# Cross-attention kernel: order of the low weight halves, the gates' products, the slot squares and the preparation

## The chip, the cores and the metric

The kernel runs on the 8 cores of one Trainium2 chip. Each core computes one of the 8 samples with its own copy of the same program; the cores exchange nothing. The metric is the device time of the slowest core in microseconds (us), the median of three runs. A core has TensorE (PE) for matrix products, VectorE (DVE), ScalarE (ACT), GpSimd (POOL), and a queue of DMA issues on SyncE (SP); ACT issues some DMAs too. Each engine works through its own list in order, and they wait for one another by semaphores.

## The reference, cut to what matters

Per sample, x is 64 slots of 256 numbers, and the context P is 1601 rows of 256. Three blocks follow one another, each on a layer-normed x and added to it: cross-attention with a GRU in three iterations, a self-attention with 16 heads, and a mixture of 8 experts. The change lies in the first.

```python
Pn = rmsnorm(P, input_norm_w)
k_proj, v_proj = Pn @ Wk.T, Pn @ Wv.T
for _ in range(3):
    q_proj = rmsnorm(slots, slot_norm_w) @ Wq.T
    scores = einsum('bkd,bmd->bkm', q_proj, k_proj) * SCALE
    attn = softmax(scores, axis=-2)              # over the slots
    attn = attn / (sum(attn, axis=-1) + EPS)     # over the context rows
    updates = einsum('bkm,bmd->bkd', attn, v_proj)
    slots = gru_cell(updates, slots, wih, whh, bih, bhh)
```

## The kernel before, in words

The program is written engine by engine, with every wait by hand. The context is 13 tiles of 128 rows (`MT`), the last one a tail; the features are 2 chunks of 128 (`C`). A product that needs more than float16 is made from a high and a low float16 half of each operand: high by high, low by high (together `HIGH`), high by low (`LOW`). The high half is a copy to float16, the low half the difference to the original.

**Preparation (s = 0).** wq and wk are multiplied into one matrix A, which DVE scales by the slot norm weights `cols` and the input norm weights `iw_row` (L978). ACT makes its high half (L411), POOL its low half (L364), and the first query waits for both. PE turns the context tiles in pairs (`turn_context`, L647), ACT takes each pair's high half (`high_context`, L398), DVE its low half (`low_context`, L1141). ACT also squares each row with a sum (`square_rows`, L403), which gives 1/rms of the rows: DVE scales it (`row_scale`, L1150), POOL raises it to -1/2 (`row_norms`, L358). ACT's list is: rows 0 to 3 squared, high half of A, slot squares, three context pairs, and so on. ACT's DMA queue holds wqk, iw_row, cols in this order; SP's holds x, const, the context and the rest.

**An iteration.** ACT squares the slots (`square_state`, L426); PE makes the `HIGH` part of the query, sums the squares (`state_squares`, L653), makes the `LOW` part. DVE adds an epsilon (`state_scale_start`, L991), POOL makes the inverse root `hr` (L370), DVE spreads it on a diagonal (`state_scale_end`, L995), PE multiplies ones by that diagonal (`spread_scale`, L659) in the middle of the first half of the scores, behind tile `SPREAD_AT` = 4 of their `HIGH` part. ACT takes the result (`take_rb`), DVE and POOL multiply it by the row scales to `rr` (`both_norms` L1017 for tiles 0 to 7, L378 for 8 to 12).

**Softmax on DVE** runs in three parts (tiles 0 to 3, 4 to 7, 8 to 12): `read` (L1026) takes scores times rr out of PSUM, `peak` (L1031) the maximum, `shift_down` (L1036) subtracts it in SBUF, ACT takes the exponential (L467, L472), `total`, `invert`, `weigh` and `attend` (L1057) finish the weights, and each part's `attend` raises `a_done`. PE then sums the update (L730). In iteration 0 `row_rms` (L1007, L1008) stands between `shift_down(0)` and `read(last)`; `biases` (L1126 to L1131) stands before `row_scale(0)`.

**Gates.** DVE divides (L1097, L1098), PE turns the update, ACT and DVE make its halves `u16` (L483, L1100), PE multiplies them by the gate weights (`gates_of_update`): reset R, candidate NX, keep gate Z, in the order quoted below. ACT takes tanh of R (L486), of Z (L489) and of the candidate (L492), DVE makes g1 (L1106), cand (L1107), keep (L1109), zh (L1110), mix (L1112) and the new state (L1113, L1116, L1120).

**Work of the next block.** Its query and key weights `aqk` are split during iterations 1 and 2: ACT scales and rounds a quarter (`scale_weights`, L440 and L442), one before and one after the softmax's exponentials of an iteration, and POOL makes the low half (`low_weights`, L351), two quarters an iteration, right behind `rr` of that iteration. SP's load of expert 4 waits for all four (`aw_lo`), PE's projections too, and POOL's next work is the inverse root of the next layer norm (`ln_scale(1)`, L344).

```python
pe.wait_ge(u_hi, s + 1)
share(R, 0, HIGH, False)
share(NX, 2 * C, HIGH, False)
pe.wait_ge(u_lo, s + 1)
share(R, 0, LOW, True).then_inc(r_full, 1)
share(NX, 2 * C, LOW, True).then_inc(n_full, 1)
share(Z, C, PASSES, True).then_inc(z_full, 1)
```

Of the kernel before, what the change touches and what calls it, by code (L numbers as in the profile page):

```python
# [19 lines left out]
ALU = mybir.AluOpType  # L20
# [6 lines left out]
P = 128  # L27
WS = 64.0
# [9 lines left out]
def perceiver_program(nc, d, shapes):  # L38
# [15 lines left out]
    with ExitStack() as ctx:  # L54
# [68 lines left out]
        diag = sb("diag", [P, N])  # L123
# [49 lines left out]
        def over(words, dt=F32):  # L173
# [49 lines left out]
            h_ready h16_hi h16_lo hsq_done ms_full ms_read hr_ready diag_done rb_full rb_ready  # L223
# [12 lines left out]
         h_ready, h16_hi, h16_lo, hsq_done, ms_full, ms_read, hr_ready, diag_done, rb_full, rb_ready,  # L236
# [89 lines left out]
        def _(pool):  # L326
# [41 lines left out]
            for s in range(ITERS):  # L368
                pool.wait_ge(ms_read, s + 1)
                pool.tensor_tensor(hr[0:N], hms[0:N], minus_half[0:N, 0:1], ALU.pow).then_inc(hr_ready, 1)  # L370
                if s == 0:
                    row_norms(0)
                    row_norms(1)

                t0, t1 = parts[2]
                pool.wait_ge(rinv_ready, 2)
                pool.wait_ge(rb_ready, s + 1)
                pool.tensor_tensor(rr[:, t0:t1], rinv[:, t0:t1].unsqueeze(2).broadcast_to([P, t1 - t0, N]),  # L378
                                   rb[:].unsqueeze(1).broadcast_to([P, t1 - t0, N]), ALU.mult).then_inc(rr_late, 1)
                if s:  # L380
                    for k in range((s - 1) * C, s * C):
                        low_weights(k)
# [6 lines left out]
        def _(act):  # L389
            act.dma_start(at["wqk"], d["wqk"]).then_inc(in_wqk, 16)  # L390
            act.dma_start(iw_row[:], d["iw_row"].broadcast_to([P, D])).then_inc(in_iw, 16)
            act.dma_start(cols[:], d["cols"]).then_inc(in_cols, 16)
# [14 lines left out]
            act.wait_ge(in_X[0], 16)  # L407
            square_rows(0, TA // 2)
# [35 lines left out]
            for s in range(ITERS):  # L444
                square_state(s)
                if s == 0:
                    for g in range(EARLY):
                        high_context(g)
                high_query(s)
                if s == 0:  # L450
                    high_context(EARLY)
                    act.wait_ge(in_X[1], 16)
                    square_rows(TA // 2, TA)
                take_rb(s)
                if s == 0:
                    for g in range(EARLY + 1, len(pairs)):
                        high_context(g)
                    act.wait_ge(in_X[2], 32)
                    square_rows(TA, MT - ST)
                    high_ih(0)  # L460
                else:
                    scale_weights((s - 1) * C)

                for k in range(2):
                    t0, t1 = parts[k]
                    act.wait_ge(shifted, 2 * s + k + 1)
                    act.activation(e32[:, t0:t1], e32[:, t0:t1], ACT.Exp,  # L467
                                   scale=float(D) ** -0.5).then_inc(exp_done, 1)

# [109 lines left out]
        def _(pe):  # L579
# [76 lines left out]
            def spread_scale(s):  # L656

                pe.wait_ge(diag_done, s + 1)
                pe.matmul(RB, ones[0:N, :], diag[0:N], start=True, stop=True).then_inc(rb_full, 1)  # L659
# [43 lines left out]
            def gates_of_update(s):  # L703
                def share(out, g0, passes, last):
                    for g in range(C):
                        col = (g0 + g) * P
                        ins = split(out[:, g * N:(g + 1) * N], lambda a, c: wih16[:, a, c, col:col + P],
                                    lambda b, c: u16[:, b, c * N:(c + 1) * N], False, last and g == C - 1, passes)
                    return ins

                pe.wait_ge(u_hi, s + 1)
                share(R, 0, HIGH, False)
                share(NX, 2 * C, HIGH, False)
                pe.wait_ge(u_lo, s + 1)
                share(R, 0, LOW, True).then_inc(r_full, 1)
                share(NX, 2 * C, LOW, True).then_inc(n_full, 1)
                if s == 0:
                    gate_of_state(s, 1)
                share(Z, C, PASSES, True).then_inc(z_full, 1)
# [14 lines left out]
            for s in range(ITERS):  # L734
                if s == 0:
                    for g in range(EARLY):
                        turn_context(g)
                query(s, HIGH, h16_hi)
                state_squares(s)
# [200 lines left out]
        def _(dve):  # L940
# [34 lines left out]
            dve.wait_ge(iw_scaled, 1)  # L975
# [16 lines left out]

            def state_scale_end(s):
                dve.wait_ge(hr_ready, s + 1)
                dve.tensor_scalar(diag[0:N], ident[0:N, 0:N], hr[0:N], None, ALU.mult).then_inc(diag_done, 1)  # L995
# [24 lines left out]
            def softmax(s):  # L1020
# [47 lines left out]
                if s == 0:  # L1068
                    dve.wait_ge(ssq_eps, 2)
                    dve.wait_ge(rinv_ready, 2)  # L1070
                    row_rms()
                dve.wait_ge(sc_full, 2 * s + 2)
# [50 lines left out]
            def biases():  # L1123
# [7 lines left out]
                dve.tensor_scalar(iw_ws[:], cols[:, C:2 * C], WS, None, ALU.mult).then_inc(iw_scaled, 1)  # L1131
# [12 lines left out]
            def row_scale(k):  # L1144

                t0, t1 = halves[k]
                dve.wait_ge(ssq_act, k + 2)
# [4 lines left out]
            for s in range(ITERS):  # L1152
# [7 lines left out]
                state_scale_end(s)  # L1160
                if s == 0:
# [4 lines left out]
                    biases()  # L1166
                    row_scale(0)
                    for g in range(EARLY + 1, len(pairs)):
                        low_context(g)
                    both_norms(s)  # L1170
                    row_scale(1)
# [285 lines left out]
```

## Time and profile before

| | us |
|---|---|
| median of three runs (lowest, highest) | 135.9 (135.86, 136.73) |
| the profiled execution | 136.43 |
| its span on the slowest core, first to last instruction | 134.6 |
| spans of the 8 cores | 131.8 to 134.6 |
| busy on that core: PE / DVE / ACT / POOL | 114.6 / 75.9 / 51.7 / 23.2 |

The profiled execution's own time is 1.8 us over its span, and 0.5 us over the median. All rows below are of that one execution. A busy PE is not PE at its peak: over a hundred of its products (L591) multiply zeros to keep it occupied, and the others are pipelined. Each engine's rows give the start of an instruction, its duration, and in brackets how long the engine had been idle and what released it.

### The profile page before, as it was taken

What the parts mean: (1) busy time and instruction counts of PE and PEld (TensorE: products, weight loads), DVE (VectorE), ACT (ScalarE), POOL (GpSimd) and SP (SyncE); (2) the same over time, 40 slices, a digit from 0 to 9 for tenths busy, and PEclk for the clock granted to TensorE, in tenths of its full rate; (3) what the DMA queues carried; (4) which work ended last, traced back from release to release, by engine and by line L of the source; (5) the groups of instructions that cost most, each with busy time, mean ns of one, the idle gap of its engine ahead of it and who ended that gap; (6) DMA issues with size and microseconds to landing.
All of it is one profiled execution on the core that took longest, in us unless ns stands there. A gap on an engine that the chain in (4) does not pass through costs nothing.

```text
span 134.6 us, 3169 instructions; the slowest of 8 cores (131.8 to 134.6 us)
## 1 busy us (share of the span) xinstructions
PE 114.6 (85%) x1290; PEld 72.8 (54%) x1290; DVE 75.9 (56%) x248; ACT 51.7 (38%) x157; POOL 23.2 (17%) x31
## 2 busy tenths in 40 slices
PE   6697899989989879798798998109979999999993
PEld 2185687658949566494663494003637432454572
DVE  0135296999649972679727316998753386222320
ACT  3004776667126293362931035066151022222220
POOL 7010624600004706047060100000000100000000
PEclk9999999999999999999999999965899999999999
DMA  4689899998999999100004999996000000000000
GB/s 129 131 212 262 250 343 308 294 301 234 338 304 322 353 302 316 69 5 0 0 5 146 271 262 314 307 321 260 0 0 0 0 0 5 0 0 0 5 0 19
DMA packets 7756, 21.51 MB, mean 160 GB/s; under 512 B 957, under 2 KB 4799, under 8 KB 6335
## 3 DMA queue, kind: packets, MB, share of 16 engines
q1 hardware_dynamic: 7311, 20.66, 49.8%
q10 hardware_dynamic: 432, 0.66, 2.1%
q8 instruction: 10, 0.16, 0.5%
q14 instruction: 3, 0.02, 0.1%
HBM read 21.26 MB, written 0.07 MB: 158 GB/s over the span
## 4 chain that ended last, share of the span: by engine, by line
PE 36%; issue 25%; DVE 18%; ACT 9%; DMA 8%; POOL 1%; SPq 1%; POOLq 0%; DVEq 0%
PE bank L900 10%; DMA arena<-in_ctx_main 8%; PE bank L917 6%; PE bank L584 6%; ACT e L472 4%; PE bank L591 3%; DVE e L1036 3%; ACT aqk L403 2%; PE bank L908 2%; PE bank L647 2%; DVE e L1026 2%; PE bank L730 2%; DVE mx L1031 2%; PE bank L697 1%; DVE e L1057 1%
## 5 line engine op out<-in xcount | busy, mean ns | idle before, releaser
L591 PE MATMUL bank<-idle 128*128 128x512 f16 x101 | 29.7, 427 | 8.3 <-DVE arena L1283 6.5
L591 PEld LDWEIGHTS bank<-idle 128*128 128x128 f16 x101 | 10.0, 109 | 19.7 <-DVE arena L1283 7.3
L730 PE MATMUL bank<-arena,e 128*64 128x129 f32 x156 | 10.6, 278 | 2.9 <-DVE e L1057 2.2
L730 PEld LDWEIGHTS bank<-arena,e 128*64 128x64 f32 x156 | 8.4, 136 | 5.7 <-DVE e L1057 5.7
L351 POOL TENSOR_TENSOR aqk<-aqk 128x1024 f16<-128x1024 f32 x4 | 9.0, 2258 | 11.3 <-ACT aqk L442 11.3
L1363 DVE SCALAR_TENSOR_TENSOR arena<-arena,bank 128x256 f32<-128x256 f32 x8 | 3.4, 420 | 10.7 <-ACT arena L568 10.7
L568 ACT ACTIVATE arena<-bank 128x256 f32<-128x256 f32 x8 | 3.1, 384 | 15.4 <-PE bank L900 15.4
L584 PE MATMUL bank<-q,arena 128*128 128x64 f16 x234 | 7.9, 193 | 0.7 <-ACT q L430 0.7
L344 POOL TENSOR_TENSOR ln_r<-ln_var,minus_half 128x1 f32<-128x1 f32 x3 | 1.7, 558 | 39.4 <-DVE ln_var L959 39.4
L584 PEld LDWEIGHTS bank<-q,arena 128*128 128x128 f16 x234 | 7.2, 98 | 1.3 <-ACT q L430 1.0
L403 ACT ACTIVATE aqk<-arena 128x256 f16<-128x256 f32 x11 | 4.4, 405 | 8.6 <-DMA arena<-in_ctx_main 8.6
L900 PE MATMUL bank<-gu_early,arena 128*64 128x512 f32 x32 | 7.3, 597 | 0.0
L647 PE MATMUL bank<-const,arena 128*128 128x128 f32 x26 | 6.3, 408 | 0.9 <-DMA arena<-in_ctx_main 0.9
L584 PE MATMUL bank<-h,arena 128*128 128x64 f16 x108 | 5.4, 198 | 1.6 <-DVE h L1116 0.9
L647 PEld LDWEIGHTS bank<-const,arena 128*128 128x128 f32 x26 | 5.0, 218 | 2.2 <-DMA arena<-in_ctx_main 1.7
L1141 DVE TENSOR_TENSOR arena<-bank,arena 128x512 f16<-128x512 f32 (+1 forms) x7 | 4.4, 647 | 3.1 <-ACT arena L398 3.0
L584 PEld LDWEIGHTS bank<-h,arena 128*128 128x128 f16 x108 | 4.4, 101 | 3.0 <-DVE h L1116 1.9
L623 PE MATMUL bank<-arena 128*128 128x512 f32 (+1 forms) x16 | 5.6, 491 | 0.0
L472 ACT ACTIVATE e<-e,shift 128x64 f32<-128x64 f32 x15 | 5.0, 336 | 0.8 <-DVE shift L1083 0.8
L467 ACT ACTIVATE e<-e 128x256 f32<-128x256 f32 x6 | 2.5, 416 | 6.1 <-DVE e L1036 6.1
L370 POOL TENSOR_TENSOR hr<-hms,minus_half 64x1 f32<-64x1 f32 x3 | 1.6, 549 | 17.1 <-DVE hms L991 17.1
L1036 DVE TENSOR_TENSOR e<-e,mx 128x256 f32<-128x256 f32 x6 | 4.6, 760 | 0.0
(197 smaller groups left out, 224.7 us busy)
## 6 DMA issues: line engine op xcount, KB each, us to landing
gu_early<-in_gu SPq DMA_DIRECT2D x4, 1024.0 KB, 22.2
aqk<-in_aqk SPq DMA_DIRECT2D x1, 2048.0 KB, 16.2
dn_early<-in_dn SPq DMA_DIRECT2D x4, 512.0 KB, 22.7
aqk<-in_gu SPq DMA_DIRECT2D x2, 1024.0 KB, 9.5
arena<-in_gu SPq DMA_DIRECT2D x2, 1024.0 KB, 12.8
arena<-in_ctx_main SPq DMA_DIRECT2D x3, 512.0 KB, 11.0
av<-in_av SPq DMA_DIRECT2D x1, 1024.0 KB, 18.3
wo<-in_wo SPq DMA_DIRECT2D x1, 1024.0 KB, 19.1
```

The source lines that it names most:

```text
L351: pool.tensor_tensor(aqk16[:, w, 1, c], aqk32[:, w, c], aqk16[:, w, 0, c], ALU.subtract).then_inc(aw_lo, 1)
L403: ins = act.activation(junk[:, t].rearrange("p (c n) -> p c n", c=C), X[:, t, :, 0:P], ACT.Square, accum_out=ms[:, t:t + 1])
L472: ins = act.activation(e32[:, t], e32[:, t], ACT.Exp, scale=float(D) ** -0.5, bias=shift[:, t:t + 1], accum_out=sm[:, t:t + 1])
L584: ins = pe.matmul(out, stat(a, c), mov(b, c), start=(first and i == 0), stop=(last and i == len(todo) - 1))
L591: pe.matmul(bank[:, b, :], idle16[:, 0:P], idle16[:], start=True, stop=True)
L623: last = pe.matmul(out, wv[:, o, e * P:(e + 1) * P], wihT[:, o, g0:g1], start=(o == 0), stop=(o == C - 1))
L647: last = pe.transpose(XTP[g][:, c, (t - t0) * P:(t - t0 + 1) * P], X[:, t, c, 0:P], ident)
L730: last = pe.matmul(U[c * N:(c + 1) * N], e32[:, t], X[:, t, c], start=(t == 0), stop=(t == MT - 1))
L900: last = pe.matmul(UP[e % UPS][h * N:(h + 1) * N], x3T[:, c * N:(c + 1) * N], gu_of(e)[:, c, h].rearrange("p g n -> p (g n)"), start=(c == 0),
L917: last = pe.matmul(OUT[c * N:(c + 1) * N], hidT[:, e % 2, j, h * N:(h + 1) * N], dn_of(e)[:, f, c], start=(e == 0 and f == 0), stop=(e == ...
L1036: dve.tensor_tensor(e32[:, t0:t1], e32[:, t0:t1], bc(mx[:, t0:t1]), ALU.subtract).then_inc(shifted, 1)
L1141: dve.tensor_tensor(XT16[:, 1, :, t0 * P:t1 * P], XTP[g], XT16[:, 0, :, t0 * P:t1 * P], ALU.subtract).then_inc(XT_lo, 1)
```

## The change

Six edits, all within the cross-attention:

1. POOL waits for the last `attend` of the iteration (`a_done`, 3s + 3) before its two low weight halves.
2. The reset gate's `HIGH` and `LOW` products come first, then all those of the candidate, then Z as before.
3. In iterations 1 and 2 `state_squares` stands ahead of the query's `HIGH` part.
4. The diagonal is gone: PE multiplies `hr`, read as a 64x128 broadcast, by the identity, and waits for POOL's `hr_ready` instead of DVE.
5. ACT's queue loads cols first, then wqk and iw_row. `iw_ws` (a 128x2 scaling) moves out of `biases` to ahead of A. ACT makes the high half of A before any row squares; the row squares are spread between the context pairs, in smaller steps, and `row_scale` waits for the new counts.
6. `biases` moves behind `row_rms` in the softmax of iteration 0, `row_scale(1)` ahead of `both_norms`, and `high_ih(0)` behind ACT's first exponential.

```diff
@@ pool
                 if s:
+                    pool.wait_ge(a_done, 3 * s + 3)
                     for k in range((s - 1) * C, s * C):
                         low_weights(k)
@@ scalar
+            act.dma_start(cols[:], d["cols"]).then_inc(in_cols, 16)
             act.dma_start(at["wqk"], d["wqk"]).then_inc(in_wqk, 16)
             act.dma_start(iw_row[:], d["iw_row"].broadcast_to([P, D])).then_inc(in_iw, 16)
-            act.dma_start(cols[:], d["cols"]).then_inc(in_cols, 16)
-            act.wait_ge(in_X[0], 16)
-            square_rows(0, TA // 2)
             for c in range(C):
                 act.wait_ge(A_scaled, c + 1)
...
                 if s == 0:
-                    for g in range(EARLY):
-                        high_context(g)
+                    act.wait_ge(in_X[0], 16)
+                    high_context(0)
+                    square_rows(0, 2)
+                    high_context(1)
+                    square_rows(2, TA // 2)
+                    high_context(2)
                 high_query(s)
                 if s == 0:
+                    act.wait_ge(in_X[1], 16)
+                    square_rows(TA // 2, TA // 2 + 2)
                     high_context(EARLY)
-                    act.wait_ge(in_X[1], 16)
-                    square_rows(TA // 2, TA)
+                    square_rows(TA // 2 + 2, TA)
                 take_rb(s)
                 if s == 0:
+                    act.wait_ge(in_X[2], 32)
                     for g in range(EARLY + 1, len(pairs)):
                         high_context(g)
-                    act.wait_ge(in_X[2], 32)
-                    square_rows(TA, MT - ST)
-                    high_ih(0)
+                        t = TA + g - EARLY - 1
+                        square_rows(t, t + 1)
...
                     act.activation(e32[:, t0:t1], e32[:, t0:t1], ACT.Exp,
                                    scale=float(D) ** -0.5).then_inc(exp_done, 1)
+                    if s == 0 and k == 0:
+                        high_ih(0)
@@ tensor
-                pe.wait_ge(diag_done, s + 1)
-                pe.matmul(RB, ones[0:N, :], diag[0:N], start=True, stop=True).then_inc(rb_full, 1)
+                pe.wait_ge(hr_ready, s + 1)
+                pe.matmul(RB, hr[0:N].broadcast_to([N, P]), ident[0:N, 0:N], start=True, stop=True).then_inc(rb_full, 1)
...
                 share(R, 0, HIGH, False)
-                share(NX, 2 * C, HIGH, False)
                 pe.wait_ge(u_lo, s + 1)
                 share(R, 0, LOW, True).then_inc(r_full, 1)
-                share(NX, 2 * C, LOW, True).then_inc(n_full, 1)
+                share(NX, 2 * C, PASSES, True).then_inc(n_full, 1)
...
+                if s:
+                    state_squares(s)
                 query(s, HIGH, h16_hi)
-                state_squares(s)
+                if s == 0:
+                    state_squares(s)
                 query(s, LOW, h16_lo)
@@ vector
-            dve.wait_ge(iw_scaled, 1)
+            dve.tensor_scalar(iw_ws[:], cols[:, C:2 * C], WS, None, ALU.mult).then_inc(iw_scaled, 1)
+            dve.wait_ge(iw_scaled, 2)
...
-            def state_scale_end(s):
-                dve.wait_ge(hr_ready, s + 1)
-                dve.tensor_scalar(diag[0:N], ident[0:N, 0:N], hr[0:N], None, ALU.mult).then_inc(diag_done, 1)
...
                     row_rms()
+                    biases()
...
-                dve.wait_ge(ssq_act, k + 2)
+                dve.wait_ge(ssq_act, (4, 7)[k])
...
-                    biases()
                     row_scale(0)
                     for g in range(EARLY + 1, len(pairs)):
                         low_context(g)
+                    row_scale(1)
                     both_norms(s)
-                    row_scale(1)
```

## Rows read from the trace of the kernel before

**Rows 1.** View of the cores: span, mean granted TensorE clock.

```profile
core 2: 134.6 us, clock 0.975
```

**Rows 2.** Page, part 4: the chain that ended last, shares by engine.

```profile
PE 36%; issue 25%; DVE 18%; ACT 9%; DMA 8%; POOL 1%; SPq 1%; POOLq 0%; DVEq 0%
```

**Rows 3.** One line's instructions: ns min/median/max, first and last start, forms.

```profile
L1036 DVE TENSOR_TENSOR e<-e,mx x6: 407/416/1453, 25.7 to 62.0; 128x256 f32<-128x256 f32 x6
L1007 DVE TENSOR_TENSOR arena<-ms_eps,rinv x2: 165/433/701, 26.0 to 26.7; 128x12 f32<-128x12 f32 x2
```

**Rows 4.** Timeline, softmax of iteration 1: start us, us, engine, line, operation.

```profile
44.00 2.39 POOL L351 TENSOR_TENSOR aqk<-aqk 128x1024 f16<-128x1024 f32 x1 [0.80 <-ACT aqk L442]
45.22 1.45 DVE L1036 TENSOR_TENSOR e<-e,mx 128x256 f32<-128x256 f32 x1
46.70 0.42 ACT L467 ACTIVATE e<-e 128x256 f32<-128x256 f32 x1 [1.85 <-DVE e L1036]
```

**Rows 5.** Timeline, from the last attend to the new state of iteration 1.

```profile
49.60 0.49 DVE L1057 TENSOR_TENSOR e<-e,rw 128x320 f32<-128x320 f32 x1
50.12 1.06 ACT L442 ACTIVATE aqk<-aqk 128x1024 f16<-128x1024 f32 x1
51.25 2.12 POOL L351 TENSOR_TENSOR aqk<-aqk 128x1024 f16<-128x1024 f32 x1 [4.86 <-ACT aqk L442]
...
52.90 0.29 DVE L1100 TENSOR_TENSOR u<-bank,u 128x128 f16<-128x128 f32 x1 [0.83 <-ACT u L483]
...
52.92 1.22 PE L584 MATMUL bank<-u,arena 128*128 128x64 f16 x36
...
54.02 0.29 DVE L1106 SCALAR_TENSOR_TENSOR g<-rz,bank 128x128 f32<-128x128 f32 x1 [0.83 <-ACT rz L486]
...
54.55 0.22 DVE L1109 TENSOR_SCALAR keep<-rz 128x128 f32<-128x128 f32 x1
...
54.69 0.28 DVE L1110 SCALAR_TENSOR_TENSOR zh<-rz,h 128x128 f32<-128x128 f32 x1
```

**Rows 6.** Timeline, start of iteration 2: squares, query, inverse root, its spread.

```profile
55.73 0.31 ACT L426 ACTIVATE hsq<-h 128x128 f32<-128x128 f32 x1 [0.75 <-DVE h L1113]
...
55.96 0.41 PE L584 MATMUL bank<-h,arena 128*128 128x64 f16 x8 [0.52 <-DVE h L1116]
...
56.30 0.39 PE L653 MATMUL bank<-ones,hsq 128*64 128x1 f32 x4
...
56.62 0.29 PE L584 MATMUL bank<-h,arena 128*128 128x64 f16 x4
...
57.54 0.25 DVE L995 TENSOR_SCALAR diag<-const,hr 64x64 f32<-64x64 f32 x1
...
57.97 0.43 PE L659 MATMUL bank<-diag,ones 64*128 64x64 f32 x2
```

**Rows 7.** The chain that ended last, core 2, preparation: start us, us, what.

```profile
12.00 1.71 ACT aqk L403 x8
```

**Rows 8.** Timeline of core 2: the first query on PE.

```profile
15.53 0.58 PE L584 MATMUL bank<-h,arena 128*128 128x64 f16 x8 [0.67 <-POOL arena L364]
```

**Rows 9.** Timeline of core 0, iteration 0: biases, first read, late rr, last read.

```profile
18.49 0.14 DVE L1126 TENSOR_TENSOR bias<-cols 128x4 f32<-128x4 f32 x1
...
21.90 0.76 DVE L1026 TENSOR_TENSOR e<-bank,rr 128x256 f32<-128x256 f32 x2
...
23.32 0.90 POOL L378 TENSOR_TENSOR rr<-rinv,rb 128x320 f32<-128x320 f32 x1
...
24.39 0.48 DVE L1026 TENSOR_TENSOR e<-bank,rr 128x320 f32<-128x320 f32 x1
```

**Rows 10.** Timeline of core 2: an issue on ACT's DMA queue.

```profile
1.18 0.46 ACTq L391 DMA_DIRECT2D iw_row<-in_iw_row  x1
```

**Rows 11.** View of the DMA issues, two of ACT's queue: KB, us to landing.

```profile
iw_row<-in_iw_row ACTq DMA_DIRECT2D x1, 128.0 KB, 7.5
...
cols<-in_cols ACTq DMA_DIRECT2D x1, 8.0 KB, 9.7
```

More of the change, by code:

```diff
@@ L122, in perceiver_program @@
         hr = sb("hr", [P, 1])
-        diag = sb("diag", [P, N])
         rb = sb("rb", [P, N])
@@ L222, in perceiver_program @@
             idle_made XT_full XT_hi XT_lo ssq_act sq_done ssq_dve ssq_eps rinv_ready rms_done aw_scaled aw_hi aw_lo
-            h_ready h16_hi h16_lo hsq_done ms_full ms_read hr_ready diag_done rb_full rb_ready
+            h_ready h16_hi h16_lo hsq_done ms_full ms_read hr_ready rb_full rb_ready
             q_full q_hi q_lo sc_full rr_done rr_late sc_read peaked shifted shift_done exp_done summed inverted weighed
@@ L235, in perceiver_program @@
          idle_made, XT_full, XT_hi, XT_lo, ssq_act, sq_done, ssq_dve, ssq_eps, rinv_ready, rms_done, aw_scaled, aw_hi, aw_lo,
-         h_ready, h16_hi, h16_lo, hsq_done, ms_full, ms_read, hr_ready, diag_done, rb_full, rb_ready,
+         h_ready, h16_hi, h16_lo, hsq_done, ms_full, ms_read, hr_ready, rb_full, rb_ready,
          q_full, q_hi, q_lo, sc_full, rr_done, rr_late, sc_read, peaked, shifted, shift_done, exp_done, summed, inverted,
@@ L1130, in biases @@
                 dve.scalar_tensor_tensor(bias16[:, 1], bias32[:], WS, bias16[:, 0], ALU.mult, ALU.subtract).then_inc(b_lo, 1)
-                dve.tensor_scalar(iw_ws[:], cols[:, C:2 * C], WS, None, ALU.mult).then_inc(iw_scaled, 1)
             def low_state_weights(c):
@@ L1159, in _ @@
                 low_query(s)
-                state_scale_end(s)
                 if s == 0:
```

## The prediction

> **What bounds the kernel now.** I read the cores first: the slowest, core 2, spans 134.6 us at a clock of 0.975 [rows 1], so no throttle explains the time. The chain of waits comes next. No engine holds even half of it: PE has 36% and DVE 18%, and a quarter is issue [rows 2]. This is a chain of short dependent instructions handed from engine to engine, so an edit is worth what it shortens in that chain and nothing more. Then one line against itself: `shift_down` (L1036) runs six times on the same shape, at a median of 416 ns and a maximum of 1453 [rows 3]. The same shape taking 3.5 times as long is the thing to see in this profile. The timeline shows when: POOL makes a low weight half from 44.00 to 46.39, `shift_down(1)` starts inside it at 45.22 and ends at 46.67, 0.28 behind POOL's end, and ACT, which has been idle for 1.85 us, gets its exponential only then [rows 4]. Iteration 2 repeats it, as the last start at 62.0 shows. `row_rms` in iteration 0 has a partner too: 701 ns against 165 [rows 3].
>
> **Edit 1, the low halves behind the last attend.** What is removed: 1.45 less the usual 0.42 is 1.03 us, twice, 2.07 us. It lies wholly on the path: ACT's exponential waits for this very instruction, and DVE's own next maximum stands behind it. After it all of DVE and ACT up to the last `attend` moves forward by 1.03; no other engine is late there, because PE only fills with zeros until the first weights come.
>
> Where the work goes: the last `attend` ends at 50.09 (49.60 and 0.49), and POOL starts some 0.07 behind its releaser (ACT's L442 ends at 51.18, POOL starts at 51.25) [rows 5]. The first half runs 50.16 to 52.28 at 2.12 us, and the second, whose high half is ready at 51.18, to 54.40. All these times are on the clock of before; the real ones are 1.03 earlier. Up to there DVE only runs instructions that read PSUM and at most one SBUF operand. L1100 at 52.90 already ran inside a low half and took its usual 0.29 [rows 5], so I count these at nothing. The first DVE instructions with all operands in SBUF are keep at 54.55 and zh at 54.69 [rows 5]. They clear POOL's end by 0.15 and 0.29. At 2.39 us each, as the half in rows 4 took while it shared the time with DVE's first `shift_down`, POOL would end at 54.94 and zh at 55.22 instead of 54.97: 0.25 an iteration. I take 0, since 2.12 was measured beside just these neighbours, and keep 0.5 us in all as the upper bound.
>
> This margin is where a page speaks against the change. The Trainium skill (SBUF — State Buffer, section Who interferes with whom) says that a DVE instruction with two SBUF inputs, or a `tensor_scalar` in a two-port mode, and a GpSimd instruction that reads SBUF exclude each other for the whole instruction. By that keep would be held as well as zh. The Trainium skill (Perfetto Trace Analysis, section Per-engine timelines) adds that a GpSimd instruction's span in a profile is unreliable. By both the sum would be worse by up to the 0.5 that the rows give anyway.
>
> Who waits for POOL meanwhile: its queue holds `hr` of the next iteration, asked for only behind the squares at 56.30 [rows 6], and behind iteration 2 `ln_scale(1)`, later still. SP's load of expert 4 and the projections wait for the fourth half. It ended 3.28 us behind the last `attend` (51.25 and 2.12, less 50.09) and will end 4.31 behind it, 1.03 more, but that `attend` comes 2.07 sooner. No one gets it later. Cost 0.
>
> **Edit 2, reset gate first.** PE starts 36 products at 52.92 over 1.22 us, about 0.029 apart [rows 5]. Today 16 of them cover the wait for the low half of u (L1100 ends at 53.19). Afterwards only 8 do, until 53.16, so PE stalls to about 53.25. R is then complete after 12 instead of 20 products, 0.15 to 0.2 sooner. But g1 also needs the candidate's 24th product, which comes 0.07 to 0.1 later than now; now it waits for R's tanh until 54.02. So g1 gains 0.07, and Z, keep and zh lose about 0.07. Both meet at mix. I take 0, bounds -0.1 and +0.1 an iteration. In iteration 0 the low half of u is long ready and Z ends the chain behind other products: 0.
>
> **Edit 3, squares ahead of the query.** Today: `HIGH` at 55.96, the squares at 56.30, `LOW` at 56.62 [rows 6]. The squares need ACT's hsq, which ends at 56.04, so PE starts at about 56.09 instead of 55.96. The squares take 0.33 (56.30 to 56.62), `HIGH` 0.25 without the switch to float32 behind it: `LOW` at 56.67, 0.05 late. It delays the query and all behind it: +0.1 us for two iterations, bounds 0 and +0.3 (the full 0.13 each). The squares themselves come 0.2 sooner, but nobody uses it, see next.
>
> **Edit 4, no diagonal.** DVE's 0.25 [rows 6] leaves the path to the spread. But PE takes the spread only at its place in its list, at 57.97, and the diagonal was done at 57.79. PE did not wait for it. Gain 0. Loading a broadcast instead of ones is a form that the trace doesn't show; the nearest row is the spread itself, 0.43. I take the same, and at worst half as long again, 0.2 an iteration.
>
> **Edits 5 and 6, preparation.** ACT squares four rows for 1.71 us [rows 7] ahead of A's high half, and PE's first query waits 0.67 us for the low half [rows 8]. ACT's squares now come later, so the query comes 0.67 sooner. But the softmax weights are needed at the end of the preparation. There DVE and ACT decide, which core 0 shows: from the first `read` at 21.90 to the last at 24.39 DVE goes through 2.49 us of work [rows 9]. The 0.53 of blocked `row_rms` [rows 3] may go; 0.6 of `biases`, which now starts at 18.49 [rows 9] in a stretch where DVE waits for ACT anyway, comes in. And POOL's late rr (0.90, from 23.32) moves forward with its input, against `shift_down(0)`, and blocks that for up to 0.4 instead. The first `read` should come 0.3 earlier, as the row squares are interleaved. In all: -0.3 - 0.53 + 0.6 + 0.35, about +0.1, and I take +0.15 for iw_row landing last of its queue. Bounds: -0.67, if the query's gain comes through, and +0.6, if all of `biases` is added and nothing is gained.
>
> **The sum.** -2.07 + 0 + 0 + 0.1 + 0 + 0.15 = -1.8 us. From the profiled execution's 136.43 that is 134.6; it stood 0.5 over the median, and from the median's 135.9 it is 134.1, my forecast.
>
> **Rivals.**
> - *The preparation's gain comes through.* PE's 0.67 of waiting [rows 8] is gone, and nothing in DVE's list gives it back: -2.07 + 0.1 - 0.67 = -2.6, so 133.3. For it: that wait is real on the slowest core. Against it: `biases` in the busiest stretch.
> - *A new stall at the gates, and a longer preparation.* POOL's halves run into zh (+0.5), or the spread or the squares take their bounds, or the preparation +0.6. Two of these leave -0.9: 135.0. For it: a margin of only 0.15 us. Against it: the 2.12 us are measured.
> - *The change doesn't do what it says:* `shift_down` stays at 1.45 because something else than POOL makes it slow. Then about 136.1. Against it: it starts inside POOL's span and ends just behind it, and `row_rms` shows 701 against 165 ns [rows 3, 4].
> - *Slower: iw_row, now the last of its queue, lands behind the context.* It lands at 8.7, 7.5 behind its issue at 1.18 [rows 10, 11]. cols, issued third, half a us behind it, lands at 11.4 [rows 11], so third place alone costs up to 2.7 us. From its landing DVE, ACT and POOL need about 2.4 to the low half of A (0.3 to scale it, 0.9 for A, 1.1 for the two halves). At 11.4 that is 13.8, still ahead of the query's 14.86. From a landing at 13.1 the query comes later than now, and from 15.1 the whole kernel is slower. At 16.5 it costs 3.4 more than now and the kernel takes 137.3. Against it: cols with its 128 small rows got through beside the same traffic.
>
> **How the numbers follow.** Forecast 0.52, preparation gains 0.17, new stalls 0.19, does nothing 0.06, slower 0.06. A measurement of this kernel tells about 1% from no change, so faster starts below 134.54. The forecast's own range, from the bounds of edits 2 and 3 and half of those of 5 and 6, is 133.6 to 134.9, and some five in six of it lie below that line (0.44). With the preparation's gain (0.17) and a little of the third case (0.02) that makes 0.63 for faster. The rest of these cases and the one that does nothing make 0.31 for the same, 0.06 is slower. The range leaves out the last two cases and the far end of the third: 133.1 to 135.3.
>
> **What the profile after would show.** Edit 1: all six L1036 near 0.42 us, both L351 of an iteration starting 0.07 behind the last L1057, ending ahead of keep; wrong, if L1109, L1110 or L1112 take over 0.4. Edit 2: tanh of R sooner, mix at the same distance from the turned update. Edit 3: from the new state to the query's copy 0.05 more. Edit 4: rb no sooner relative to the scores. Edits 5 and 6: the query on PE without its wait, the last `read` of iteration 0 nearly where it was relative to the context's landing. The forecast fails most easily if the preparation's ends move by more than I take, since its DMAs and three engines are only bounded.

## The result, and the profile after

| | before | after |
|---|---|---|
| median, us (lowest to highest, runs) | 135.93 (135.86 to 136.73, 4) | 134.32 (134.15 to 134.62, 4) |
| ratio after / before, 95% interval | | 0.9871 [0.983, 0.9913] |
| the profiled execution, us | 136.43 | 134.21 |
| its span on the slowest core, us | 134.6 (core 2) | 132.4 (core 0) |

The change is 1.6 us faster; the interval of the ratio allows 1.2 to 2.3. The forecast was 134.1 and the range 133.1 to 135.3. In some executions a few cores show a lower granted clock and take longer; the ratios, here and below, leave these out.

The page of the profile after, its head, the start of part 1, the first line of part 4 and one group of part 5, against [rows 1, 2, 4]:

```profile
span 132.4 us, 3170 instructions; the slowest of 8 cores (129.6 to 132.4 us)
PE 112.5 (85%) x1290; PEld 71.3 (54%) x1290; DVE 73.7 (56%) x245; ACT 51.6 (39%) x157; POOL 22.9 (17%) x31
PE 32%; issue 25%; DVE 18%; ACT 8%; DMA 7%; SPq 6%; POOL 2%; POOLq 0%; DVEq 0%
L350 POOL TENSOR_TENSOR aqk<-aqk 128x1024 f16<-128x1024 f32 x4 | 8.4, 2130 | 11.9 <-DVE e L1062 11.9
```

DVE's busy time fell by 2.2 us though it lost only three instructions of 0.25: most of what it lost was waiting inside instructions. The low halves, L350 now, cost 2130 ns each instead of 2258, and their releaser is the last `attend`.

One line's instructions in the profile after, `shift_down`, which answers to [rows 3] (ns min/median/max):

```profile
L1041 DVE TENSOR_TENSOR e<-e,mx x6: 412/414/753, 24.5 to 60.2; 128x256 f32<-128x256 f32 x6
```

The 1453 is gone. One of 753 is left; it is `shift_down(0)` of iteration 0, see below. The timeline of iteration 1 after, which answers to [rows 4, 5]:

```profile
44.48 0.42 DVE L1041 TENSOR_TENSOR e<-e,mx 128x256 f32<-128x256 f32 x1
...
44.94 0.42 ACT L471 ACTIVATE e<-e 128x256 f32<-128x256 f32 x1 [0.82 <-DVE e L1041]
...
47.83 0.49 DVE L1062 TENSOR_TENSOR e<-e,rw 128x320 f32<-128x320 f32 x1
48.40 4.22 POOL L350 TENSOR_TENSOR aqk<-aqk 128x1024 f16<-128x1024 f32 x2 [5.94 <-DVE e L1062]
52.81 0.23 DVE L1115 TENSOR_SCALAR keep<-rz 128x128 f32<-128x128 f32 x1
52.95 0.28 DVE L1116 SCALAR_TENSOR_TENSOR zh<-rz,h 128x128 f32<-128x128 f32 x1
```

`shift_down(1)` takes 0.42, ACT's wait shrank from 1.85 to 0.82 us, and both halves run from 48.40 to 52.62, behind the last `attend` and 0.19 us ahead of keep. That is the margin the forecast gave as 0.15.

**How the experiments are read.** The times of two kernels differ by where the context lands and where the clock rises on the slowest core. Distances inside a core repeat far better, so four of them carry the verdicts, taken on all 8 cores of a profiled execution. "Tail to first read" and "tail to state 1" run from the start of POOL's squares of the context's tail to the first `read` and to the first new state, "state 1 to 3" over iterations 1 and 2. The table gives the value that cores share within some 0.03 us: most of the eight for the first to last read and for state 1 to 3, but only two to six for the two that start at the tail. Every other core lies above it, by up to 2.8 us; the last section shows one that PE's work made late. Where no value is shared, the range stands. So the table tells what the program takes when nothing else holds it up, and not what the slowest core took.

| kernel | tail to first read | first to last read, iteration 0 | tail to state 1 | state 1 to 3 | time, us, or ratio |
|---|---|---|---|---|---|
| before | 6.50 | 2.49 | 20.78 | 33.53 | |
| after | 5.71 | 2.92 | 20.43 | 31.46 | 0.987 |
| only_low | 6.50 | 2.49 | 20.78 | 31.45 | 0.988 |
| no_low | 5.71 | 2.92 | 20.43 | 33.53 | 1.004 |
| bias_back | 5.71 | 2.30 | 19.80 | 31.46 | 0.983 |
| cols_last | 5.9 to 8.3 | 2.92 | 20.6 to 23.0 | 31.45 | 0.987 |
| order_back | 5.71 | 2.92 | 20.43 | 31.45 | 135.1 |
| diag_back | 6.10 | 2.93 | 20.83 | 31.46 | 135.3 |
| spread_early | 5.71 | 2.92 | 20.43 | 31.45 | 134.8 |
| pool_late | 5.71 | 2.92 | 20.43 | 31.72 | 136.4 |
| best | 5.39 | 2.30 | 19.49 | 31.46 | 0.984 |
| best_last | 5.5 to 6.1 | 2.30 | 19.5 to 20.3 | 31.46 | 0.980 |

Ratios are to the kernel before on the same chip; a single time stands beside 136.2 of the kernel before.

### The profile page after: what moved, and what is told of

Read it like the earlier page. It is cut to its first block, busy times and chain, and to the rows that moved or that the text cites. A ratio compares the mean times of both kernels' runs of the same rounds, so it can differ in the third digit from the quotient of the medians.

```text
span 132.4 us, 3170 instructions; the slowest of 8 cores (129.6 to 132.4 us)
## 1 busy us (share of the span) xinstructions
PE 112.5 (85%) x1290; PEld 71.3 (54%) x1290; DVE 73.7 (56%) x245; ACT 51.6 (39%) x157; POOL 22.9 (17%) x31
## 4 chain that ended last, share of the span: by engine, by line
PE 32%; issue 25%; DVE 18%; ACT 8%; DMA 7%; SPq 6%; POOL 2%; POOLq 0%; DVEq 0%
PE bank L908 11%; DMA arena<-in_ctx_tail 7%; PE bank L925 6%; SPq L293 5%; PE bank L590 4%; ACT e L478 4%; PE bank L597 2%; PE bank L916 2%; DVE e L1031 2%; PE bank L735 2%; DVE e L1041 2%; DVE mx L1036 2%; DVE rr L1022 2%; PE bank L703 1%; DVE e L1062 1%
## 5 line engine op out<-in xcount | busy, mean ns | idle before, releaser
L597 PE MATMUL bank<-idle 128*128 128x512 f16 x101 | 29.0, 419 | 8.3 <-DVE arena L1286 6.5
L350 POOL TENSOR_TENSOR aqk<-aqk 128x1024 f16<-128x1024 f32 x4 | 8.4, 2130 | 11.9 <-DVE e L1062 11.9
L653 PE MATMUL bank<-const,arena 128*128 128x128 f32 x26 | 4.9, 326 | 0.7 <-DMA arena<-in_ctx_tail 0.4
L590 PE MATMUL bank<-h,arena 128*128 128x64 f16 x108 | 4.7, 193 | 0.0
L410 ACT ACTIVATE arena<-A 128x256 f16<-128x256 f32 x2 | 0.8, 418 | 9.4 <-DVE A L987 9.4
```

The source lines that it names most:

```text
L350: pool.tensor_tensor(aqk16[:, w, 1, c], aqk32[:, w, c], aqk16[:, w, 0, c], ALU.subtract).then_inc(aw_lo, 1)
L590: ins = pe.matmul(out, stat(a, c), mov(b, c), start=(first and i == 0), stop=(last and i == len(todo) - 1))
L597: pe.matmul(bank[:, b, :], idle16[:, 0:P], idle16[:], start=True, stop=True)
L653: last = pe.transpose(XTP[g][:, c, (t - t0) * P:(t - t0 + 1) * P], X[:, t, c, 0:P], ident)
```

## The experiments

**Edit 1 alone.**

```diff
                 if s:
+                    pool.wait_ge(a_done, 3 * s + 3)
                     for k in range((s - 1) * C, s * C):
                         low_weights(k)
```

> The kernel before with edit 1 alone: the low weight halves wait for the last attend. Theory (POOL's low half holds DVE's shift_down): all six shift_down take 0.41 to 0.42 us, no 1.45; the distance from new state 1 to new state 3, 33.54 us before and 31.46 after the whole change, becomes 31.5; the total falls by 2.07 from 135.93 to 133.9, which is the whole gain and a little more than the change brings. Rival (something else slows shift_down, or a part of the gain is due to the other edits): the 1.45 stays, or the distance only falls by a part of 2.07.

Measured: no `shift_down` is over 0.42 us on any core, state 1 to state 3 falls from 33.53 to 31.45 (three cores took longer, up to 32.99; on that one the granted clock was 0.57 between 40 and 44 us), and nothing ahead of it moves (tail to state 1 20.78 as before). The theory holds to 0.01 us for the distance. The time fell by less: the ratio is 0.9879 [0.9836, 0.9921], 1.6 us with an interval of 1.1 to 2.2, which still holds the 2.07.

**All but edit 1.**

```diff
-                    pool.wait_ge(a_done, 3 * s + 3)
```

> The changed kernel without edit 1: the low halves run right behind rr again. Theory: two shift_down at 1.45, state 1 to state 3 back at 33.5 us, total 134.32 + 2.07 = 136.4, so the other edits together cost some 0.4 us against before. Rival (the preparation's gain comes through and edit 1 brings less): 135.3 or below, under the kernel before.

Measured: two `shift_down` of 1.45 us, state 1 to 3 at 33.53. The ratio to the kernel before is 1.004 [1.0003, 1.0077]. So the rival falls: the other five edits together gain nothing in time, and if anything they cost up to 1 us (expected was 0.4). The distances say that they gain 0.35 us from the tail to state 1. Both can be true if the tail lands later; what became of that follows with the order of the DMAs.

The four kernels with the low halves right behind rr (before, before_again, no_low, cols_first_only) have 64 iterations of this kind on their 32 cores, and they show how the hold works. In each of the 64 one `shift_down` ends 0.28 us behind POOL's first low half. In 60 it is `shift_down(1)`, at 1.45. In the other four, DVE came to `shift_down(0)` 0.24 to 0.63 us after POOL had begun; in three of them, all of cols_first_only, the granted clock had stood at 0.50 to 0.85 between 56 and 60 us. Timeline of core 0, kernel before, iteration 1:

```profile
40.46 0.76 DVE L1026 TENSOR_TENSOR e<-bank,rr 128x256 f32<-128x256 f32 x2 [0.31 <-PE bank L584]
...
41.54 2.12 POOL L351 TENSOR_TENSOR aqk<-aqk 128x1024 f16<-128x1024 f32 x1 [0.81 <-ACT aqk L442]
41.79 2.16 DVE L1036 TENSOR_TENSOR e<-e,mx 128x256 f32<-128x256 f32 x1
```

In the one shown DVE had waited 0.31 us for PE's scores and `shift_down(0)` is held until POOL's half is done; `shift_down(1)` is then free. The stretch from state 1 to 3 is 34.49 instead of 33.53, and 34.50 on the three other cores of this kind. So edit 1 gives back 1.03 us an iteration where DVE comes first, and more where POOL does. In the 60 others POOL's half takes 2.39 instead of 2.12: there it begins 0.01 to 0.02 us behind `shift_down(0)` and pays the 0.27 itself.

**`biases` back in its old place.**

```diff
@@ softmax, iteration 0
                     row_rms()
-                    biases()
@@ preparation
+                    biases()
                     row_scale(0)
```

> The changed kernel with biases back ahead of row_scale(0). Theory (biases in the softmax of iteration 0 lengthens DVE's busiest stretch): first to last read of iteration 0, 2.92 us after the change and 2.49 before, falls by some 0.6 to 2.3, the first read moves by 0 to 0.3 later since POOL's first row scales start later, total 133.9 to 134.2. Rival (that stretch waits for POOL's late rr anyway): the distance stays near 2.9 and a wait takes the place of the biases.

Measured: first to last read 2.30 instead of 2.92, the first read still 5.71 behind the tail, as after the change, and tail to state 1 19.80, 0.63 less. Ratio 0.9825 [0.977, 0.988] against 0.9871 of the whole change, so the time agrees in direction, not beyond its interval. The rival that something else would fill the gap falls. DVE in iteration 0 in the profile after shows where the 0.62 went:

```profile
24.48 0.75 DVE L1041 TENSOR_TENSOR e<-e,mx 128x256 f32<-128x256 f32 x1
25.16 0.17 DVE L1012 TENSOR_TENSOR arena<-ms_eps,rinv 128x12 f32<-128x12 f32 x1
...
25.46 0.15 DVE L1132 TENSOR_TENSOR bias<-cols 128x4 f32<-128x4 f32 x1
25.53 0.15 DVE L1133 COPY bias<-cols 128x2 f32<-128x2 f32 x1
25.60 0.15 DVE L1134 COPY bias<-cols 128x2 f32<-128x2 f32 x1
25.79 0.17 DVE L1135 TENSOR_SCALAR bias<-bias 128x8 f16<-128x8 f32 x1
25.99 0.17 DVE L1136 SCALAR_TENSOR_TENSOR bias<-bias 128x8 f16<-128x8 f32 x1
26.08 0.48 DVE L1031 TENSOR_TENSOR e<-bank,rr 128x320 f32<-128x320 f32 x1
```

Five instructions fill 25.46 to 26.08 without a gap, and the read waits for nothing else. The 0.75 is `shift_down(0)`, held by POOL's late rr as forecast: rr runs from 24.23 to 24.95. `row_rms` is down from 0.70 to 0.17 in exchange.

**cols last again on ACT's DMA queue, and cols first alone.**

```diff
-            act.dma_start(cols[:], d["cols"]).then_inc(in_cols, 16)
             act.dma_start(at["wqk"], d["wqk"]).then_inc(in_wqk, 16)
             act.dma_start(iw_row[:], d["iw_row"].broadcast_to([P, D])).then_inc(in_iw, 16)
+            act.dma_start(cols[:], d["cols"]).then_inc(in_cols, 16)
```

> The changed kernel with ACT's DMA queue in the old order (wqk, iw_row, cols). After the change const was used 0.6 us later and the product for A 0.55 later than before, as means over the cores (7.94 against 7.34, 8.41 against 7.85), and the context's tail 0.56 later. Theory A (cols in front delays what lands early): const back at 7.3, total 133.8. Theory B (landings only differ from run to run, and cols in front costs nothing): const stays within 0.3 of 7.94 or moves by as much between any two runs, total 134.3, and A is ready later by up to 1 us without anyone waiting for it, as the query is behind the context's pairs.

Measured: const 7.64, product 7.99, tail 15.95 as means over the cores, ratio 0.9869 [0.9788, 0.9949]. Tail as theory A wanted, const between the two, time unchanged. That left it open, so the one line was moved in the kernel before:

> The kernel before with cols first on ACT's DMA queue and nothing else. Mean over the cores of the start of the tail's squares: 16.30 to 16.85 in six kernels with cols in front, 15.86 to 16.19 in four with cols last. Theory A (the order moves the tail): 16.4 or later, product for A at 8.2 or later. Theory B (not the order but something else of the change, or chance): 16.0 and 7.9.

Measured, in one profiled execution: tail 15.78, product 7.82. That speaks against theory A for the kernel before: cols in front alone made neither later. Over all profiles the mean tail is 16.34 in nine with cols first (15.78 to 16.85) and 15.93 in five with cols last (15.62 to 16.19). That difference is not shown to be the order's, and it is not explained. It is what a part of the missing gain could hide in: 0.35 gained behind the tail and 0.4 lost ahead of it.

**Gates and squares in the old order.**

```diff
+                share(NX, 2 * C, HIGH, False)
                 pe.wait_ge(u_lo, s + 1)
                 share(R, 0, LOW, True).then_inc(r_full, 1)
-                share(NX, 2 * C, PASSES, True).then_inc(n_full, 1)
+                share(NX, 2 * C, LOW, True).then_inc(n_full, 1)
@@
-                if s:
-                    state_squares(s)
                 query(s, HIGH, h16_hi)
-                if s == 0:
-                    state_squares(s)
+                state_squares(s)
```

> The changed kernel with the old order of the gates' products and the squares behind the query's HIGH part (edits 2 and 3 undone). From the new state to the query's copy on ACT: 1.57 us now, 1.54 before; from the divided update to mix: 3.33 now, 3.36 before. Theory: the two edits are worth 0.03 each with opposite signs, these distances return to 1.54 and 3.36 and state 1 to state 3 stays at 31.46 within 0.03. Rival (one of them sets when POOL's inverse root or the candidate is ready): the iteration changes by more than 0.05.

Measured: 1.54 and 3.36 on every core, state 1 to 3 at 31.45. Edits 2 and 3 are worth 0.03 us each an iteration, the first a gain and the second a loss. In the profile after, tanh of R comes 0.15 sooner, but g1 follows the products and not the tanh any more:

```profile
51.15 1.31 PE L590 MATMUL bank<-u,arena 128*128 128x64 f16 x36
...
51.80 0.28 ACT L492 ACTIVATE rz<-bank 128x128 f32<-128x128 f32 x1 [0.71 <-PE bank L590]
...
52.22 0.29 DVE L1112 SCALAR_TENSOR_TENSOR g<-rz,bank 128x128 f32<-128x128 f32 x1 [0.81 <-PE bank L590]
```

The 36 products take 1.31 us instead of the 1.22 of [rows 5]: that is the stall for the low half of u, 0.09.

**The diagonal back.**

```diff
-                pe.wait_ge(hr_ready, s + 1)
-                pe.matmul(RB, hr[0:N].broadcast_to([N, P]), ident[0:N, 0:N], start=True, stop=True).then_inc(rb_full, 1)
+                pe.wait_ge(diag_done, s + 1)
+                pe.matmul(RB, ones[0:N, :], diag[0:N], start=True, stop=True).then_inc(rb_full, 1)
```

(with `state_scale_end` on DVE behind `low_query`, as before)

> The changed kernel with the diagonal back (edit 4 undone). Theory: PE takes the spread at its place in its list, so nothing moves in iterations 1 and 2: from the query's copy on ACT to the copy of the spread 1.48 to 1.49 us as after the change, state 1 to state 3 at 31.46. In iteration 0, where PE waits for POOL's root since the change (0.24 us of idle time ahead of the spread at 19.20), DVE's 0.25 comes on top: tail to state 1 20.43 + 0.3 = 20.7. Rival (the diagonal was on the path of the iterations): 31.46 grows by 0.1 or more.

Measured: state 1 to 3 at 31.46, copy to copy 1.49. The first read is 6.10 behind the tail instead of 5.71, and tail to state 1 is 20.83, 0.40 more than after the change and 0.1 more than expected; six of the eight cores agree on it. So edit 4 is worth nothing in the iterations and 0.40 us in iteration 0, where the change has made POOL's root the last to arrive. The forecast had not seen this.

**The spread two tiles sooner.**

```diff
-    SPREAD_AT = 4
+    SPREAD_AT = 2
```

> The changed kernel with the spread behind tile 2 of the scores' HIGH part instead of tile 4, which edits 3 and 4 make possible, as the root is ready at 39.77 and the scores start at 39.78. Theory (the scores' first half ends at the same time as rr is ready, so rr sooner gains nothing): state 1 to state 3 stays within 0.1 of 31.46, and DVE waits for PE ahead of the first read. Rival (rr alone is on the path): 0.25 sooner in each of two iterations, 30.96.

Measured: 31.45, nothing. Timeline of DVE in iteration 1 of this kernel:

```profile
41.23 0.69 DVE L1022 TENSOR_TENSOR rr<-rinv,rb 128x512 f32<-128x512 f32 x1
42.20 0.76 DVE L1031 TENSOR_TENSOR e<-bank,rr 128x256 f32<-128x256 f32 x2 [0.28 <-PE bank L590]
```

On all 8 cores rr starts 0.24 us sooner behind the new state (3.08 instead of 3.32), and the first read starts where it did (4.05): DVE now waits 0.28 for PE's scores. The two chains behind the new state were level within 0.04, so shortening the inverse root's alone cannot pay.

**The low halves later by one instruction.**

```diff
                     pool.wait_ge(a_done, 3 * s + 3)
+                    pool.memset(filler[:], 0.0).then_inc(filled, 1)
```

(filler is a scratch tile of 128x520; in iteration 2 the instruction waits for the first one)

> The changed kernel with one more instruction on POOL between the wait for the last attend and the low halves: it zeroes a scratch tile of 128x520, as one of 0.54 us does at the kernel's start. It asks what the margin of 0.19 us between the end of the low halves (52.62) and keep (52.81) is worth. Theory (POOL's reads hold DVE's instructions with all operands in SBUF): the halves end some 0.35 behind keep's usual start; zh, and keep if a tensor_scalar of that form is held too, end only behind them; an iteration grows by 0.2 to 0.4 from 15.73, so state 1 to state 3 is 31.9 to 32.3 us against 31.46. Rival (the closing instructions don't feel POOL): keep 0.23, zh 0.28 and 31.46 as before.

Measured: state 1 to 3 31.72, 0.27 more, 0.13 an iteration, where 0.2 to 0.4 was expected. Timeline of its slowest core in iteration 1:

```profile
50.36 0.53 POOL L386 MEMSET filler<- 128x520 f32 x1 [5.92 <-DVE e L1067]
50.85 4.21 POOL L352 TENSOR_TENSOR aqk<-aqk 128x1024 f16<-128x1024 f32 x2
...
54.79 0.35 DVE L1120 TENSOR_SCALAR keep<-rz 128x128 f32<-128x128 f32 x1
55.07 0.28 DVE L1121 SCALAR_TENSOR_TENSOR zh<-rz,h 128x128 f32<-128x128 f32 x1
```

The halves end at 55.06. keep starts inside them and ends at 55.14, 0.08 behind them, 0.13 longer than its usual 0.22. So the danger of the forecast is real, and the first victim is keep, a `tensor_scalar` with a single SBUF operand; zh starts when POOL is done. The price is small because keep has only a short remainder to wait for. The Trainium skill (SBUF — State Buffer, Who interferes with whom) names `tensor_scalar` in a two-port mode beside the instructions with two SBUF inputs. By that rule keep can be held like them, and this trace agrees, with 0.35 against 0.22.

**Two more moves in iteration 0.** The profile after has a wait that the one before did not have. Timelines of POOL and PE in the preparation, after, core 0:

```profile
17.45 1.18 POOL L366 TENSOR_TENSOR aqk<-arena 128x256 f32<-128x256 f32 x2 [3.03 <-DMA arena<-in_ctx_tail]
18.59 0.55 POOL L369 TENSOR_TENSOR hr<-hms,minus_half 64x1 f32<-64x1 f32 x1
...
19.20 0.43 PE L665 MATMUL bank<-const,hr 64*128 64x64 f32 x2 [0.24 <-POOL hr L369]
```

POOL waits 3.03 us for the context's tail, squares it for 1.18, and only then makes the root of the slots, whose input has been there since 16.35 (L1000 at 16.20, 0.15). PE's spread waits 0.24 for it. Two moves:

```diff
@@ pool
-            pool.wait_ge(in_X[2], 32)
-            for t in range(MT - ST, MT):
-                pool.tensor_tensor(sq[:, t - MT + ST], X[:, t, :, 0:P], X[:, t, :, 0:P], ALU.mult).then_inc(sq_done, 1)
...
                 pool.tensor_tensor(hr[0:N], hms[0:N], minus_half[0:N, 0:1], ALU.pow).then_inc(hr_ready, 1)
                 if s == 0:
+                    pool.wait_ge(in_X[2], 32)
+                    for t in range(MT - ST, MT):
+                        pool.tensor_tensor(sq[:, t - MT + ST], X[:, t, :, 0:P], X[:, t, :, 0:P],
+                                           ALU.mult).then_inc(sq_done, 1)
@@ vector
                     row_scale(0)
+                    biases()
                     for g in range(EARLY + 1, len(pairs)):
@@ softmax, iteration 0
                     row_rms()
-                    biases()
```

> The changed kernel with two more moves in iteration 0: biases stands between row_scale(0) and the next context pairs, where DVE waits for ACT, and POOL makes the slots' inverse root ahead of the tail's squares instead of behind them. Theory (after the change the first spread waits for POOL, whose root stands behind 1.18 us of squares that wait for the context's tail; then biases costs 0.6): tail to state 1 falls from 20.43 to 19.8 by biases and to 19.4 by the root; first to last read 2.3; total 133.3. Rival (PE's own transposes of the tail pairs or the scores' weights are the next bound): 19.8 and no less, total 133.7.

> The same with ACT's DMA queue in the old order, cols last. The tail's squares began at 16.30 as a mean over the cores after the change, 16.42 and 16.45 in two more kernels with cols in front, and at 15.86, 16.02 and 15.95 in three with cols last. Theory A (cols in front holds the context up by 0.4 us): tail at 15.95 again and the total 0.4 below the kernel with the same moves and cols in front. Theory B (only the landing of single runs): no such difference in the tail, totals equal within 0.3.

(`best_last` is `best` with cols last again on ACT's DMA queue.)

Measured: `best` 133.83 against 136.17 of the kernel before, ratio 0.984 [0.979, 0.9891]. Tail to state 1 is 19.49 where the tail decides, first to last read 2.30. `best_last` 133.17, ratio 0.9803 [0.9728, 0.9878]; its tail is at 16.19 and that of `best` at 16.51, and the intervals of the two ratios overlap, so this settles neither theory. Timeline of POOL and PE in `best`, core 1:

```profile
13.72 0.55 POOL L366 TENSOR_TENSOR hr<-hms,minus_half 64x1 f32<-64x1 f32 x1 [1.16 <-DVE hms L1001]
...
15.68 1.19 POOL L370 TENSOR_TENSOR aqk<-arena 128x256 f32<-128x256 f32 x2 [1.41 <-DMA arena<-in_ctx_tail]
...
17.11 0.43 PE L666 MATMUL bank<-const,hr 64*128 64x64 f32 x2
```

The root is now ready 2.8 us ahead of the spread. Against the changed kernel the distances say -0.94 us (20.43 to 19.49), -0.63 of it from `biases`, as `bias_back` shows, and the other -0.31 then from the root; the time agrees in direction. Both versions are faster than the kernel before beyond their intervals. That they beat the changed one is shown for the distance, and not for the time, whose intervals overlap.

**The kernel before once more.** From the third new state to the end the cores took 62.3 to 62.6 us before and 62.4 to 63.5 after the change.

> The kernel before, unchanged, profiled once more. From the third new state to the last instruction its 8 cores took 62.24 to 62.56 us, after the change they take 62.32 to 63.49, with the longer ones at a granted clock that rises later behind DVE's long stretch before the experts. Theory (where the clock rises is chance, and the change has no part in it): some cores of the kernel before reach 62.9 or more too. Rival (the change moves this stretch to a worse place): all 8 stay at or below 62.6. It also gives the tail's squares once more: 15.86 as a mean before; within 0.3 of 16.2 would say that landings differ by chance.

Measured: 62.25 to 63.45; one core of the kernel before comes up to the longest of those after, 63.50. So the long form is not the change's own, and the rival as it was put falls. That the change has no part in it is not shown: over all profiles 3 of 32 cores took over 62.9 us there with the low halves in their old place, and 28 of 80 with edit 1. The medians are 62.46 and 62.67. Whether edit 1 makes the long form likelier stays open. The tail was at 15.62.

## Why the prediction was right, and where it missed

**Edit 1.** Forecast -2.07, measured -2.08 (33.53 to 31.45 in `only_low`). The mechanism, its place and its size were right, and so was the new place of the work: forecast POOL's end 0.15 ahead of keep, measured 0.19. Experiment `pool_late` shows that the margin is the thing to watch. One of its signs was too wide: it asked for all six `shift_down` near 0.42, though its own paragraph on the preparation foresaw the longer one of iteration 0. And it saw only one form of the hold, not the one in which POOL comes first.

**Edits 2 and 3.** Forecast 0 and +0.1 for two iterations, measured -0.06 and +0.06. The stall, the candidate's product becoming g1's releaser and the late start of the query all came as described, g1 with a gain of 0.03 instead of 0.07.

**Edit 4.** Forecast 0. Right in the iterations, shown by `diag_back` and `spread_early`. Wrong in iteration 0, where it is worth 0.40: this is the step that missed. I had worked out the spread's wait for iteration 2 and carried the answer over to the preparation, where the edits beside it change who is last.

**Edits 5 and 6.** Forecast +0.15, of which -0.3 for the first read. The stretch from the first to the last read was sized right (2.49 - 0.53 + 0.6 + 0.35 = 2.91, measured 2.92, with the three parts seen in the timeline). The first read came 0.79 sooner from the tail (6.50 to 5.71), but 0.39 of that belongs to edit 4: with the diagonal back it stands at 6.10, 0.40 sooner than before. So edits 5 and 6 without edit 4 change tail to state 1 from 20.78 to 20.83, +0.05, and the forecast had them nearly right. The last read, though, which the forecast wanted nearly where it was from the landing, came 0.36 sooner, by edit 4. Which of the moves in edits 5 and 6 brings the 0.40 of the first read no run separates; `bias_back` excludes only that it is the place of `biases`.

**The sum.** By the distances the change is worth -2.08 - 0.35 = -2.4; the profiled execution shows -2.2 and the median -1.6 with an interval down to -2.3. The forecast of -1.8 lies between. That the number fits so well is in part luck: the distances come out 0.6 better than the sum, 0.40 of it by edit 4, and some 0.8 (from -2.4 to -1.6) was lost where the sum had nothing. Where it was lost can be read from the two profiled executions, as means over the eight cores, whose span falls by 1.8 (133.0 to 131.2). Up to state 1 they gain only 0.1, since the tail is used 0.44 later and the stretch behind it is 0.53 shorter; iterations 1 and 2 gain 2.2; behind the third new state 0.5 is lost. Why the tail and the last stretch are later in one execution than in another is open. `no_low` agrees that edits 2 to 6 bring nothing in time although they bring 0.35 in distance. The range that the forecast gives itself has a slip: the bounds that it names add up to some 133.3 to 134.7, not 133.6 to 134.9.

**The rivals.** "The preparation's gain comes through" holds only in part: the distance from the tail shortened by 0.35, and the time does not show it. "New stalls" did not come at 0.19 us of margin. "Does nothing" falls with `only_low`. iw_row landing last cost nothing: in the profile after DVE scales it at 10.62 on core 0 without waiting for it, and the query on PE (15.44) stands behind the context's transposes.

## What to carry to other kernels

When one instruction of a line takes far longer than its siblings of the same shape, look at what GpSimd runs over it: moving that work behind the softmax, to where the next vector instructions read PSUM, gave back 1.03 us each time, without any work removed. Check the far end of the new place by its distance to the next instruction with all its operands in SBUF, since a later start by 0.5 us already cost 0.13 an iteration. An edit that shortens one of two level chains is worth nothing (the spread), and one that shortens something nobody waits for neither (the diagonal in iterations 1 and 2). Work that out for each stage anew: the same diagonal was worth 0.40 in iteration 0. And work moved to fill a wait should go where its engine is idle, not where it is the path.

## What the runs showed of the hardware

The hold works both ways, and two SBUF inputs are not the only case. DVE's `shift_down` waited 1.03 us for POOL, or 1.74 where POOL was first (2.16), keep (one operand, in SBUF) 0.13, while L1100 with one of its two operands in PSUM ran its usual 0.29 inside a low half. POOL in turn: the power of -1/2 of five row scales takes 1.17 us with DVE reading PSUM [rows 9], and 1.55 when it starts 0.17 behind DVE's rr of two SBUF operands. Timelines of core 0 in iteration 0, kernel before, then after:

```profile
22.07 1.17 POOL L358 TENSOR_TENSOR rinv<-ms_eps,minus_half 128x5 f32<-128x5 f32 x1 [1.00 <-DVE ms_eps L1150]
```

```profile
22.43 0.69 DVE L1022 TENSOR_TENSOR rr<-rinv,rb 128x512 f32<-128x512 f32 x1
...
22.60 1.55 POOL L357 TENSOR_TENSOR rinv<-ms_eps,minus_half 128x5 f32<-128x5 f32 x1 [1.01 <-DVE ms_eps L1155]
```

PE's speed in the first 20 us differs from core to core, whatever the kernel: a core whose first read comes 8.3 to 8.5 us behind the tail is found in before, only_low, bias_back and cols_last. Before, on core 2, the transposes and fillers of the preparation took some 1.7 times as long as on core 0. Timelines of PE, kernel before, first core 2, then core 0:

```profile
17.66 0.63 PE L591 MATMUL bank<-idle 128*128 128x512 f16 x1
18.09 1.06 PE L647 MATMUL bank<-const,arena 128*128 128x128 f32 x4
```

```profile
16.16 0.38 PE L591 MATMUL bank<-idle 128*128 128x512 f16 x1
16.56 0.63 PE L647 MATMUL bank<-const,arena 128*128 128x128 f32 x4
```

The granted clock reads 1.00 on both cores in that stretch, which is the 2.4 GHz level. The durations look like the 1.2 GHz level on core 2; that is an inference from them, and the record of the clock does not bear it out. The tail to its first read took 8.50 us instead of 6.50. So the slowest core, and with it the metric, can be 2 us late for a reason that no edit here touches: more than this change brought.
